# Turning the gates together with the rank product in a fused Perceiver layer

### What is the reference?

```python
x = x + xattn(layernorm(x), ctx, ctx, mask, ...)
x = x + attn(layernorm(x), ...)            # differential self attention
# experts, xf = layernorm(x), 1024 x 256
probs = softmax(xf @ router_w.T)           # 1024 x 8
topv, topi = top_k(probs, 2)
probs = probs * mask(topi)
probs = probs / (probs.sum(-1) + 1e-9)     # the gates
h = silu(xf @ gate_w[e] + gate_b[e]) * (xf @ up_w[e] + up_b[e])
y = sum_e probs[:, e] * (h_e @ down_w[e] + down_b[e])
x = x + y
```

### Which lines change?

In the five tiles of the loop (all closes of the pipeline but the last three), TensorE waits for the gates between the two matmuls of the rank, transposes the gates right behind them, and signals rank and gates together. VectorE copies the transposed gates right behind the positions, ahead of two of the batch's score masks and of the slots. The three last closes keep the separate transpose with its own semaphore, whose count now starts at 1 there.

```diff
-            def close_rank(t):
+            def close_rank(t, turned=False):
                 aside = place(t)
                 pe.wait_ge(chosen_ready, t - 1)
                 if not first(t, 2):
                     pe.wait_ge(slots_ready, t - 2)
                 mm(aside[:, 0:E], before[:, :], chosen[:, :], start=True, stop=False)
-                mm(aside[:, 0:E], ones_sq[:, :], chosen_sum[:, :], start=False, stop=True
-                   ).then_inc(rank_ps, 1)
+                if turned:
+                    pe.wait_ge(gates_ready, t - 1)
+                ins = mm(aside[:, 0:E], ones_sq[:, :], chosen_sum[:, :], start=False, stop=True)
+                if turned:
+                    ins = nc.tensor.transpose(aside[0:E, P:2 * P], gates[:, :], ident[:, :])
+                ins.then_inc(rank_ps, 1)
...
                     if j == 3 and close:
-                        close_rank(t)
+                        close_rank(t, not is_last(t))
...
-                    if j == 3 and close and not is_last(t):
-                        turn_gates(t)
...
             def close_gatesT(t, aside):
-                dve.wait_ge(gT_ps, t - 1)
+                if isinstance(t, int) and t >= T - 1:
+                    dve.wait_ge(gT_ps, t - (T - 2))
+                else:
+                    dve.wait_ge(rank_ps, t - 1)
                 w.tensor_copy(gatesT[:, :], aside[0:E, P:2 * P]).then_inc(gT_ready, 1)
...
                     if j == 3 and close:
                         close_rank(t, aside)
+                        if not is_last(t):
+                            close_gatesT(t, aside)
                     mask_scores(t, j, 2)
                     mask_scores(t, j, 3)
                     if j == 3 and close:
                         close_slots(t)
-                        if not is_last(t):
-                            close_gatesT(t, aside)
```

### Where does the old version spend its time?

How to read it: one execution, slowest core, us unless ns; L and a number is a source line. 1 busy time by engine, 2 the same in 40 slices (tenths; PEclk the granted TensorE clock), 3 DMA queues, 4 the chain that set the end, 5 groups by cost and what they waited for, 6 DMA issues and landing times. The chain is left out here.

```text
span 486.9 us, 11406 instructions
## 1 busy us (share of the span) xinstructions
PE 454.7 (93%) x3598; PEld 314.4 (65%) x3598; DVE 279.7 (57%) x1014; ACT 213.1 (44%) x592; POOL 189.0 (39%) x292
## 2 busy tenths in 40 slices
PE   8999999999999999999999999999888799999991
PEld 7777676686676676677677578565554366666661
DVE  4644444667667766855766767887865233333330
ACT  1266555554654555455355545633352233333330
POOL 5221043253344334444425415525543444444422
PEclk9899999999999999999899999999999899999997
DMA  8604604112700510611411112413344445555531
GB/s 266 213 23 129 222 25 151 46 35 50 156 32 22 161 54 22 162 32 43 155 28 32 34 45 93 136 44 121 26 138 92 115 130 132 132 138 131 131 75 22
DMA packets 37266, 46.16 MB, mean 95 GB/s; under 512 B 7928, under 2 KB 29440, under 8 KB 37232
## 3 DMA queue, kind: packets, MB, share of 16 engines
q1 hardware_dynamic: 31968, 39.55, 26.4%
q0 software_dynamic: 4928, 6.05, 8.1%
q10 hardware_dynamic: 336, 0.14, 0.1%
HBM read 39.78 MB, written 6.03 MB: 94 GB/s over the span
## 5 line engine op out<-in xcount | busy, mean ns | idle before, releaser
L1481 DVE CUSTOM_DVE_ANT_0 work<-bank,mask_add 128x257 f32<-128x257 f32 x128 | 49.6, 424 | 68.4 <-PE bank L823 68.0
L1311 ACT ACTIVATE work<-work,s_min 128x257 f32<-128x257 f32 x128 | 64.1, 502 | 35.8 <-DVE s_min L1481 35.6
L737 PE MATMUL bank<-arena,wk 128*128 128x256 f32 x256 | 65.7, 400 | 0.3 <-DMA arena<-in_ctxT 0.3
L751 PE MATMUL bank<-wv,arena 128*128 128x256 f32 x256 | 60.5, 379 | 0.0
L737 PEld LDWEIGHTS bank<-arena,wk 128*128 128x128 f32 x256 | 47.1, 194 | 10.9 <-issue 3.8
L751 PEld LDWEIGHTS bank<-wv,arena 128*128 128x128 f32 x256 | 48.9, 191 | 6.8
L588 POOL DMA_INDIRECT out<-work,ids x23 | 36.6, 1591 | 41.8 <-ACT work L1242 30.9
L567 POOL TENSOR_TENSOR spread<-same_query,p_inv 128x128 f32<-128x128 f32 x32 | 12.8, 400 | 87.3 <-DVE p_inv L1490 87.3
L922 PE MATMUL bank<-arena,work 128*128 x184 | 43.9, 382 | 1.9 <-ACT work L1234 1.9
L894 PE MATMUL bank<-arena,zeros 128*128 x92 | 44.5, 607 | 1.1 <-ACT zeros L1219 1.1
L1564 DVE TENSOR_TENSOR work<-bank,qT 128x512 f32<-128x512 f32 x23 | 15.9, 689 | 51.2 <-PE bank L894 51.2
(11 more groups left out here) (227 smaller groups left out, 802.8 us busy)
## 6 DMA issues: line engine op xcount, KB each, us to landing
qT<-expert_bias SPq DMA_DIRECT2D x23, 512.0 KB, 3.7
arena<-in_ctxT SPq DMA_DIRECT2D x32, 256.0 KB, 2.8
arena<-in_gate_w SPq DMA_DIRECT2D x8, 512.0 KB, 5.7
arena<-in_up_w SPq DMA_DIRECT2D x8, 512.0 KB, 7.1
arena<-in_down_w SPq DMA_DIRECT2D x8, 512.0 KB, 7.5
x_all<-in_x SPq DMA_DIRECT2D x4, 256.0 KB, 5.2
expert_x<-xn SPq DMA_DIRECT2D x8, 128.0 KB, 1.8
out<-y SPq DMA_DIRECT2D x8, 128.0 KB, 1.8
```

Source lines behind the costliest of these rows:

```text
L737: ins = mm(bank[0][:, oc * KM:(oc + 1) * KM], wk[:, c, oc * P:(oc + 1) * P], ctx_b[j][:, c, :], start=(c == 0), stop=(c == DC - 1))
L751: ins = mm(bank[1][:, kt * D:(kt + 1) * D], ctx_b[j][:, c, kt * P:(kt + 1) * P], wv[:, c, :], start=(c == 0), stop=(c == DC - 1))
L1311: a.activation(p_exp[i][:, g, :], s_m[g][:, :], ACT.Exp, bias=s_min[:, g:g + 1], scale=-1.0, accum_out=p_sum[i][:, g:g + 1]).then_inc(exp_ ...
L1481: w.tensor_tensor_reduce(out=s_m[g][:, :], in0=bank[2 + g % 2][:, 0:K], in1=mask_add[:, :], scale=1.0, scalar=BIG, op0=ALU.add, op1=ALU.mi ...
```

### What were the times without the change?

| | before |
|---|---|
| time, median of 3 (lowest, highest) | 491.64 us (488.72, 493.99) |
| the profiled execution's own time | 488.7 us |
| its span | 486.9 us |
| TensorE matmul busy | 454.7 us (93%) |
| VectorE busy | 279.7 us (57%) |
| ScalarE busy | 213.1 us (44%) |
| GpSimd busy | 189.0 us (39%) |
| mean granted TensorE clock | 0.982 |

### What was expected?

TensorE sets the loop's pace, but VectorE's work up to y limits the gain: 0.79 - 0.2 = 0.59 us per tile, 5 x 0.59 = 2.9 us, giving 488.7 us, range 484.8 to 492.0.

### Faster or slower?

The edit saved 1.1% of the run time.

| | before | after |
|---|---|---|
| time, median | 491.13 us (4 runs, 488.72 to 493.99) | 484.94 us (4 runs, 482.14 to 488.89) |
| ratio | | 0.9893, 95% interval 0.9853 to 0.9934 |
| span of the profiled execution | 486.9 us | 484.4 us |

The time fell by 1.07%, 5.3 us by the ratio (3.2 to 7.2 by its interval); the medians are 6.2 us apart. The two profiled executions differ by only 2.5 us, so the difference of their spans can't be taken for the gain: the stretches have to be compared one by one. By "granted clock" is meant the share of TensorE's full clock that a stretch got, and by a "stand" of an engine a time in which it stands still.

What follows compares the result with a forecast made beforehand.

Steps and rivals of the forecast that it cites:

- the mechanism: Loop, five tiles: TensorE's waits for positions (1.6 us) and copied gates (3.6 us) go, 5.2 us together, 1.04 us per tile.
- Which chain is the limit: Loop tile: TensorE alone gains about 1.0 us; about 0.4 us becomes a wait for keys or turned attention behind VectorE's work.
- The size of the gain per tile: Each of the loop's five tiles: 0.79 us of VectorE waiting less 0.2 us later start leaves 0.59 us.
- VectorE's copy was to start 0.2 us later: Copy at 115.20 starts when the second group of turns ends, delayed about 0.2 us by the transpose ahead of them.
- all that VectorE could save: Between VectorE's copy at 115.20 and the sum y at 118.41: same work as before, only 0.79 us of waiting.
- Behind the loop: The last three tiles keep both steps; what comes behind the loop was expected to move up with it.
- The way to a slower kernel: Masks 0.3 to 0.5 us later and the earlier transpose delay exponentials and key copies; five times 0.3 us added, 493.1 us.

### Why was the prediction right in direction and too small?

The prediction was 488.7 us (484.8 to 492.0), most likely within 1% of before; measured was 484.94 us, 1.07% less by the ratio. That is just beyond the 1% to which it gave a chance of 0.77. The direction and the mechanism held, and the gain was nearly double the 2.9 us forecast.

**The main cause.** In each of the loop's five tiles TensorE waited 0.32 us for the positions and 0.72 us for the copied gates. With the gates turned beside the rank product and copied right behind the positions both waits are gone, and a tile takes 37.62 us in place of 38.51: 4.45 us for five, or 4.25 from the first such tile to the last product of the loop, and the same in both traces of the change within 0.1 us. Neither half does it. With the transpose moved alone the kernel took 489.91 us against 489.79, since the bias product then waited 1.21 us for a copy that had not moved. With the copy moved alone a tile took 38.13 us, since VectorE stood 0.45 us until the transpose came: 0.38 of the 0.89 us.

**Which chain is the limit: right.** The prediction said that TensorE would gain about 1.0 us a tile by itself, and that VectorE's work up to y0, the softmax steps and ScalarE's copies of the keys behind them would take about 0.4 back, as a wait for the keys or for the turned attention. Measured are 1.21 us gained in the fourth batch and 0.32 given back in the next, as a wait of 0.40 us for the keys; the wait for the turned attention stayed at 0.5 to 0.6 us. With 0.5 us taken out of VectorE's softmax steps the wait for the keys vanished and a tile fell to 37.27 us (one execution).

**The size of the gain per tile: 0.59 us forecast, 0.89 measured.** Two terms were mis-sized. VectorE's copy was to start 0.2 us later for the transpose put ahead of it. The start of the second group of turns moved by only 0.11 us (2.65 to 2.76 us behind the self attention's scores), and the copy by 0.07 (3.32 to 3.39), because it had stood behind a mask as well. And 0.79 us was taken as all that VectorE could save; the stretch from that copy to y0 shrank by 0.93, from 3.21 to 2.28 us. In its old place the copy of the gates had put off the next instruction by 0.26 us (117.36 to where the wait began, 118.41 less 0.79); directly behind the positions it puts off the next one by only 0.15 us (positions to mask 0.12 before, 0.27 after). That accounts for most of the 0.14. Together it makes 0.93 - 0.07 = 0.86 in place of 0.59, close to the 0.89 measured; over the loop, 4.25 to 4.45 us in place of 2.9, or 1.3 to 1.5 us of the 2.4 us that the forecast fell short.

**The step that was left out: the granted clock.** The prediction priced each stand of TensorE (a time in which the engine stands still) as time and nothing more; it had no term for what the granted clock does behind one. In the profile of the kernel before, TensorE's clock falls to half right behind the waits of one fourth batch of the five, where it had been busy 2.99 of 4.03 us: one product of the keys (eight matmuls) takes 3.65 us in place of 1.99, and the way to the next such product is 10.50 us in place of 9.32 to 9.37. With the transpose alone moved, and the stand of 1.21 us in one piece, it fell twice in five tiles; the median of the mean clock over ten executions was 0.983 against 0.985, and the time the same within its scatter. In two traces of the change, and in those with the copy moved alone, with the shorter softmax steps or with the stand filled, it did not fall in the loop. Filling 0.6 us of the stand of 0.72 us with transposes that nobody reads, VectorE's waits and TensorE's 0.32 us wait kept, made the kernel before faster by 0.51% (0.19 to 0.83) and raised the median of the mean clock from 0.986 (16 executions) to 0.993 (11). So the stand cost the kernel before some 2.5 us (0.9 to 4.0) beyond its own length. That the change gets as much is inferred: with its 4.25 to 4.45 us it would make about 7 us, and the change measured 5.3 us (3.2 to 7.2) at first and 7.7 us (6.0 to 9.5) in a second measurement, at a median of the mean clock of 0.991 against 0.985.

The times of the second measurement allow a cross-check. Among its executions of the kernel before, the three with the highest mean clock (0.988 to 0.989) took 486.6 to 488.0 us, and the change with 0.989 took 481.8. A straight line through 18 executions of the kernel before (all but the longest) and the four of the change, with one slope for both, gives 0.44 us for each 0.001 of mean clock and puts the change 4.6 us lower at the same clock, with a standard error of 1.0. This is an estimate: it agrees with the 4.25 to 4.45 us of the loop's order and leaves about 3 us to the clock. It does not say where in the kernel the clock was won, since the mean covers the whole span and the clock fell outside the loop too: in the trace before at 12 us and at 380 us, in the first of the change at 358 and at 433 us.

The Trainium skill, page "TensorE: Matmul & The Clock Gate", section "Why this matters for your kernels", advises against idle gaps between bursts of matmuls, since they drop the clock. The direction agrees with these traces. The gaps that it names are longer than those of 0.72 and 1.21 us that the falls followed here, so by that section alone no fall was to be expected in this loop; the measurement decides.

**Behind the loop: as assumed, with scatter.** The prediction expected what comes behind the loop to move up with it. From the last loop-like product of the keys (301.43 us before, 295.18 after) to the end it was 185.5 us before and 189.2 after. The 3.7 us are not of the change: in its second trace that stretch took 184.1. In the first one TensorE stood longer for gathered rows of the experts, and the clock fell twice behind the loop, in place of once. Waits of TensorE, 295 to 480 us, before and then after:

```profile
PE bank L878 <- DMA mask_i<-expert_x,ids: 2.0, 1, 2.0
```

```profile
PE bank L878 <- DMA mask_i<-expert_x,ids: 3.5, 3, 1.9
```

The 1.9 us belong to a gather of 6.86 us, and one of the two falls stands behind it; the chain of waits, kernel after:

```profile
426.13 6.86 DMA mask_i<-expert_x,ids
...
433.47 3.30 PE bank L922 x8
```

What made that gather slow was not tried. Ahead of the loop the trace after was 0.85 us shorter (108.23 to 107.38), where the trace before has its fall at 12 us and this one has none; the second trace of the change has that fall too and stands at 108.19. So the spans add up: 0.85 and 5.40 us less, 3.75 more, 2.5 in all.

**The way to a slower kernel: seen in small, without effect.** The prediction named a way to 493.1 us: the two score masks, now behind the copy, would delay the exponentials and the copies of the keys. ScalarE's exponential did wait longer for the mask in the fourth batch, 0.73 us in place of 0.53 (1.26 with the copy moved alone). TensorE's wait for these masks did not grow, 0.6 us in four waits in both kernels, and its bias product followed the products of those exponentials with no wait.

### What carries over to other kernels?

When one engine waits twice in a row on a small chain with another (product, add, transpose, copy, product), fold the two producer steps into one signal and put the consumer's copy first among its work; here moving the producer alone gathered the wait in one place (no gain), and moving the copy alone passed part of it to the other engine (0.38 of 0.89 us a tile). Price the result by the length of the other engine's stretch, not by the wait that goes. In a stage where TensorE is otherwise full, look at what its granted clock does right behind each short stand: the stand may cost more than its own length. Filling it with unused products, as was done here with four transposes, is a cheap test of that.

### What did the runs show of the hardware?

- The granted clock of TensorE fell from 1.00 to its lower level (1.2 GHz, 0.53 in the stretch) behind stands of 0.72 and 1.21 us, in a loop in which it was busy 96% of the time (231.6 of 240 us). It did so in 3 of 10 such batches, each fall adding about 1.1 to 1.5 us: 1 of 5 behind 0.72 us and 2 of 5 behind 1.21 us, and in none of the 25 fourth batches of the five traces without a stand ahead of the bias product. Four transposes in the stand brought the median of the mean clock from 0.986 (16 executions) to 0.993 (11), and the time down by 0.51% (0.19 to 0.83).
- The transpose of a 128 x 8 block, 0.27 us by its record, cost TensorE's next work 0.11 us when it stood in a row of matmuls; VectorE's 8 x 128 copy, 0.27 us by its record, cost the next instruction 0.15 us right behind a small sum, and 0.26 us ahead of a wait.
